# A four-layer cross-attention and expert kernel on one Trainium2 core: GpSimd normalises the next element's tokens and adds the output bias in three of the four attentions

## The chip, the cores and the metric

The kernel runs on one core of one Trainium2 chip. The metric is the device time of one execution in microseconds; lower is better. Engines are called as the profile calls them: PE (TensorE, with PEld for its weight loads), DVE (VectorE), ACT (ScalarE), POOL (GpSimd) and SP (SyncE, which here only issues DMAs).

## The reference

Four layers work on `x` of shape (4, 256, 128), with a context `ctx` of shape (4, 512, 128). Each layer adds a cross-attention and then a mixture of experts to the residual:

```python
x = x + xattn_0(ctx, layernorm(x), mask0, ...)   # 16 heads of 64; keys/values of layernorm(ctx) and of layernorm(layernorm(x)); no output bias
x = x + ffn_0(layernorm(x), ...)                 # 8 experts + 1 shared
x = x + xattn_1(layernorm(x), ctx, ctx, mask1)   # 16 heads of 8; ... @ Wo.T + bo
x = x + ffn_1(layernorm(x), ...)
x = x + xattn_2(ctx, layernorm(x), Wq)           # one head of 128, causal
x = x + ffn_2(layernorm(x), ...)
x = x + xattn_3(layernorm(x), ctx, ctx, mask3)   # 16 heads of 8, biases; ... @ Wo.T + bo
x = x + ffn_3(layernorm(x), ...)
```

`layernorm(x)` is `(x - mean) / sqrt(var + 1e-5)` over the 128 features of a token. All arithmetic is in float32.

## The kernel before, in words

The kernel is written as one hand-ordered program for each engine. The stages are called `a0, f0, a1, f1, a2, f2, a3, f3` (attention and mixture of each layer), and each runs over the four batch elements `r = 0..3`; `RUNS` is the list of the 32 pairs (stage, element). The engines meet only through semaphores. The residual `X` lies in SBUF as tiles of 128 tokens x 128 features, NT = 2 tiles for an element; an element's context has CT = 4 tiles.

**What is prepared ahead.** While an engine works on one element, it interleaves small steps for the next one (`after` or `(t, r + 1)` in the code). On DVE, `ready_spread` takes mean and variance of each token tile (`bn_stats` at L1246, `bn_aggr` at L1249). POOL's `ready_next` then computes `1/sqrt(var + eps)` in `root` (L481 and L484) and signals `rstd`. DVE's `ready_normed` waits for that and writes the normalised tiles `nrm` (`normed`, L1255, one `tensor_scalar` of 128x128 for each tile) and signals `normed` for each tile. PE turns the tiles in `turn_x` (L547, L554). For `a0` there are six tiles (four of context, two of tokens); the two token tiles are normalised a second time: DVE takes their spread again in `ready_normed`, POOL a second `root`, and DVE's `ready_normed_twice` normalises them again. That is eight `tensor_scalar` for an element of `a0` and two for one of the other stages.

**a0** (`attention_pairs`) goes over 16 pairs `m` of score tiles for each element. In a pair PE makes the scores (L628), turns the probabilities (L641) and multiplies them with the values (L665); DVE adds the mask and takes the maximum (`add_bias`, L1318, two for a pair) and copies turned probabilities (L1326); ACT takes the exponentials (L1011). PE's scores of a pair wait for DVE's two `add_bias` of the pair before. DVE's steps for the next element lie behind pair m = 4 (`ready_spread`), 6 (`ready_normed`), 7 (`ready_normed_twice`) and ahead of pair 9 (`ready_context`); PE's `turn_x` lies in pair 8.

**a1 and a3** (`attention`) go over 4 x 16 pairs `p`, with `r, i = divmod(p, 16)`: element and pair within it. Here PE makes two score tiles of 512 keys (L713), turns (L725) and multiplies (L752); DVE has two `add_bias` (L1397) and one `copy_turned` (L1406) for a pair; ACT two exponentials (L1062) and one copy (L1069). PE's scores of a pair wait again for both `add_bias` of the pair before. DVE's small steps lie behind the copy of a certain pair: `ready_spread` at i = 1, `add_output_bias(r - 1)` at i = 2 (L1428: `X += bo`, two `tensor_tensor` of 128x128, then a wait for its own result), `ready_normed` at i = 3, `add_output(r - 1)` at i = 13 (L1435: `X +=` the projected output). PE projects the values (`project`, L601) at i = 4. For the last element the output bias and the output are added behind the last pair. In a3 the mask of the next element (`mask_bias`, L1489) is made at i = 2 for the first three elements.

**POOL** does little: for each entry of `RUNS` it runs `ready_next` of the following entry. For `f1` this ends with a power of 0.5 (L504) that waits for DVE (`f1_r_mid`), and for `f2` with another one (L500). Each step waits in order, so what stands behind one on POOL starts only when it is through.

Of the kernel before, what the change touches and what calls it, by code (L numbers as in the profile page):

```python
# [14 lines left out]
ALU = mybir.AluOpType  # L15
# [21 lines left out]
ELEMENTS = 4  # L37
# [3 lines left out]
def build(nc, a, out):  # L41
# [12 lines left out]
    with ExitStack() as ctx:  # L54
# [112 lines left out]
        for t in PHASES:  # L167
            if t[0] == "a":
                names += [t + "_" + n for n in ("proj", "ev_dve", "ev_act", "qproj", "qm", "scores", "biased", "exped",
                                                "turned", "pt_dve", "y")]  # L170
                if t != "a2":
                    names += [t + "_" + n for n in ("pt_act", "av", "o_raw", "r", "oT")]
                    names += [t + "_" + n for n in (("linv", "qm_act") if t == "a0" else ("parted", "on", "oT_sb"))]
            else:
                names += [t + "_" + n for n in ("logits", "logit", "r_act", "comb", "up", "act", "down", "y_used")]
                names += ["f0_h"] if t == "f0" else [t + "_" + n for n in ("combT", "combT_sb", "b2", "r_mid")]
        names += ["f1_r_pool", "f2_sh", "f2_gl", "f2_e_stats", "f2_e_rstd"]
        s = {n: sem(n) for n in names}
        k_sent = [sem(f"k_sent{g}") for g in range(4)]
# [34 lines left out]
        def contracted(t, u):  # L214

            old = u - 24 // (KV0 // P)
            return old // ATT[t]["hpc"] + 1 if old >= 0 else 0

        def nth(t, r):
            return RUNS.index((t, r))  # L220

        def before(t, r, name):

            once = {"stats": NT, "rstd": 1, "normed": NT, "xT": NT, "xnT": 1, "x_done": NT}[name]
            more = {"stats": CT + NT, "rstd": 1, "normed": CT + NT, "xT": CT, "xnT": 1}.get(name, 0)
            return once * nth(t, r) + more * min(nth(t, r), ELEMENTS)
# [236 lines left out]
        def _(pool):  # L463
# [21 lines left out]

            n_pool = [0]

            def ready_next(t, r):

                n = before(t, r, "stats")  # L490
                if t == "a0":
                    pool.wait_ge(s["stats"], n + CT + NT)
                    root(mv[:], var_eps[:], rstd[:], s["rstd"])
                    n += CT + NT
                pool.wait_ge(s["stats"], n + NT)
                root(mv[:, CT:CT + NT, :], var_eps[:, CT:CT + NT], rstd[:, CT:CT + NT], s["rstd"])
                if t == "f2":

                    pool.wait_ge(s["f2_r_mid"], since(t, r, "r_mid") + 1)
                    nc.gpsimd.tensor_tensor(rt[3][:], euler[:], rt[1][:], ALU.pow).then_inc(s["f2_r_act"], 1)  # L500
                if t == "f1":

                    pool.wait_ge(s["f1_r_mid"], since(t, r, "r_mid") + 1)
                    nc.gpsimd.tensor_tensor(rt[3][:], rt[2][:], pos_half[:], ALU.pow).then_inc(s["f1_r_pool"], 1)  # L504

            ready_next(*RUNS[0])
            for n, (t, r) in enumerate(RUNS):
# [12 lines left out]
                                              wqkv[a_t][:, 0:2, :].rearrange("p w (c b i) -> p (w c) i b", i=8, b=2))                             .then_inc(s["w_ordered"], 1)  # L520
                if n + 1 < len(RUNS):
                    ready_next(*RUNS[n + 1])
                if t == "f2":
                    pool.wait_ge(s["f2_e_stats"], since(t, r, "e_stats") * NT + NT)
                    root(end_mv[:], end_var[:], end_rstd[:], s["f2_e_rstd"])
# [699 lines left out]
        def _(dve):  # L1225
# [3 lines left out]
            def link(ins):  # L1229

                step[0] += 1
                ins.then_inc(s["dve_step"], 1)
                dve.wait_ge(s["dve_step"], step[0])
# [33 lines left out]
            def ready_normed(t, r):  # L1267

                n, m = before(t, r, "rstd"), before(t, r, "normed")
                normed(token_tiles(t, r), n + 1)  # L1270
                if t == "a0":
                    dve.wait_ge(s["normed"], m + CT + NT)
                    spread(twice(CT))

            def ready_normed_twice(t, r):

                if t == "a0":
                    normed(twice(CT), before(t, r, "rstd") + 2)

            def ready_context(t, r):  # L1280
# [104 lines left out]
            def attention(t, after):  # L1385
# [33 lines left out]
                                    linv[:, hs, :].rearrange("p j (q o) -> p q j o", o=1).broadcast_to([P, NT, hpc, 8]),  # L1419
                                    ALU.mult).then_inc(s[t + "_oT"], 1)  # L1420

                def add_output_bias(r):

                    for k in range(NT):
                        if t == "a3" and k == 0:

                            dve.wait_ge(s["bo3"], 1)
                        ins = v.tensor_tensor(X[:, r, k, :], X[:, r, k, :], (bo3_all if t == "a3" else bo[t])[:], ALU.add)  # L1428
                    link(ins)

                def add_output(r, bank):

                    dve.wait_ge(s[t + "_y"], NT * (r + 1))
                    for k in range(NT):
                        v.tensor_tensor(X[:, r, k, :], X[:, r, k, :], ps[:, bank, S + P * k:S + P * k + P], ALU.add) \  # L1435
                            .then_inc(s["x_done"], 1)

                for p in range(ELEMENTS * PAIRS + 2):
# [10 lines left out]
                    c, k = divmod(p - per - 2, per)  # L1449
                    if c >= 0 and k == 3:  # L1450
                        normalize(c)
                    if 1 <= r < ELEMENTS and i == 2:
                        add_output_bias(r - 1)
                    if 1 <= r < ELEMENTS and i == 13:
                        add_output(r - 1, 7)
                    if r < ELEMENTS and i == 1:
# [7 lines left out]
                    if r == ELEMENTS - 1 and i == 12 and after[0] != "f1":  # L1464
                        ready_weights(*after)

                add_output_bias(ELEMENTS - 1)
                normalize(nch * ELEMENTS - 1)
                if after[0] == "f1":
                    ready_weights(*after)  # L1470
# [275 lines left out]
```

## Time and profile before

| | |
|---|---|
| Time, median of 3 runs | 1157.17 us (1156.27 to 1160.21) |
| Profiled execution | 1161.78 us, of which span 1160.0 us |
| Busy: PE / PEld | 1017.4 us (88%) / 786.4 us (68%) |
| Busy: DVE / ACT / POOL | 747.0 us (64%) / 663.9 us (57%) / 71.8 us (6%) |
| Stages on the span, us | a0 21 to 430, f0 to 527, a1 to 682, f1 to 738, a2 to 780, f2 to 909, a3 to 1065, f3 to 1160 |

The profile is of one execution, and its own time is 4.6 us above the median of the runs. The busy shares are means over stages with different limits: a stage must be read by itself. A duration of a DVE instruction overlaps the next one's start by some tenths of a microsecond, so the pace of a row of instructions is read from start to start.

### The profile page before, as it was taken

What the parts mean: (1) busy time and instruction counts of PE and PEld (TensorE: products, weight loads), DVE (VectorE), ACT (ScalarE), POOL (GpSimd) and SP (SyncE); (2) the same over time, 40 slices, a digit from 0 to 9 for tenths busy, and PEclk for the clock granted to TensorE, in tenths of its full rate; (3) what the DMA queues carried; (4) which work ended last, traced back from release to release, by engine and by line L of the source; (5) the groups of instructions that cost most, each with busy time, mean ns of one, the idle gap of its engine ahead of it and who ended that gap; (6) DMA issues with size and microseconds to landing.
All of it is one profiled execution on the core that took longest, in us unless ns stands there. A gap on an engine that the chain in (4) does not pass through costs nothing. (4 is left out here: it accounts for less than half of the span.)

```text
span 1160.0 us, 26605 instructions
## 1 busy us (share of the span) xinstructions
PE 1017.4 (88%) x10022; PEld 786.4 (68%) x10022; DVE 747.0 (64%) x2355; ACT 663.9 (57%) x1351; POOL 71.8 (6%) x109
## 2 busy tenths in 40 slices
PE   5989999998999989997888877789999678888998
PEld 2667567656756779985555556568988455556888
DVE  3587478558747756667999955543333699995232
ACT  1566366456736744437889854234444589885443
POOL 2000000000000010000000021111110000000000
PEclk9999999999999999997999997759999699999999
DMA  5330000000000000013321100000001221110000
GB/s 149 84 107 3 1 1 2 1 1 2 2 1 2 2 29 2 1 38 114 94 52 44 31 1 1 0 1 2 1 2 37 94 74 44 45 42 2 5 6 10
DMA packets 38140, 32.73 MB, mean 28 GB/s; under 512 B 11175, under 2 KB 29822, under 8 KB 37886
## 3 DMA queue, kind: packets, MB, share of 16 engines
q1 hardware_dynamic: 38014, 31.03, 9.7%
q8 instruction: 81, 1.33, 0.5%
q14 instruction: 45, 0.37, 0.1%
HBM read 17.89 MB, written 0.52 MB: 16 GB/s over the span
## 5 line engine op out<-in xcount | busy, mean ns | idle before, releaser
L1062 ACT ACTIVATE prob<-prob,negmax 128x512 f32<-128x512 f32 x256 | 171.6, 722 | 17.0 <-DVE negmax L1397 16.7
L902 PEld LDWEIGHTS ps<-big,vals 128*128 128x128 f32 x1184 | 144.7, 192 | 7.0 <-DVE vals L1613 3.1
L1318 DVE CUSTOM_DVE_ANT_0 prob<-ps,bias 128x768 f32<-128x768 f32 x128 | 121.2, 951 | 43.4 <-PE ps L628 43.2
L902 PE MATMUL ps<-big,vals 128*128 128x128 f32 x1184 | 146.7, 276 | 1.5 <-DVE vals L1613 1.4
L1397 DVE CUSTOM_DVE_ANT_0 prob<-ps,bias 128x512 f32<-128x512 f32 x192 | 124.7, 687 | 14.2 <-PE ps L713 11.2
L1188 ACT ACTIVATE vals<-ps,bup_f 128x256 f32<-128x256 f32 x244 | 101.9, 478 | 52.1 <-PE ps L863 51.8
L1011 ACT ACTIVATE prob<-prob,negmax 128x768 f32<-128x768 f32 x128 | 120.0, 937 | 15.1 <-DVE negmax L1318 9.3
L713 PE MATMUL ps<-kst,qst_m 64*128 64x512 f32 x256 | 69.0, 524 | 49.5 <-DVE negmax L1397 39.6
L863 PE MATMUL ps<-xnT,big 128*128 128x256 f32 x448 | 107.0, 384 | 5.9 <-ACT vals L1188 5.9
L1623 DVE SCALAR_TENSOR_TENSOR X<-ps,comb,X 128x128 f32<-128x128 f32 x192 | 57.5, 344 | 79.0 <-PE ps L902 76.3
L628 PE MATMUL ps<-keysT,qm 64*128 64x512 f32 (+1 forms) x512 | 98.9, 503 | 8.1 <-DVE qm L1303 2.9
L665 PE MATMUL ps<-probT,vals 128*64 128x128 f32 x1536 | 98.0, 277 | 2.8 <-DVE probT L1326 2.8
L725 PEld LDWEIGHTS ps<-ident,prob 64*128 64x128 f32 x2048 | 94.6, 146 | 7.9 <-issue 1.8
L1018 ACT COPY probT<-ps 128x384 f32<-128x384 f32 x128 | 61.4, 480 | 61.7 <-PE ps L641 61.0
L863 PEld LDWEIGHTS ps<-xnT,big 128*128 128x128 f32 x448 | 82.0, 192 | 18.1 <-ACT vals L1188 7.5
L1069 ACT COPY probT_heads<-ps 128x512 f32<-128x512 f32 x128 | 75.6, 590 | 30.0 <-PE ps L725 25.5
L725 PE MATMUL ps<-ident,prob 64*128 64x64 f32 x2048 | 92.6, 231 | 0.0
L713 PEld LDWEIGHTS ps<-kst,qst_m 64*128 64x128 f32 x256 | 28.7, 196 | 94.1 <-issue 86.8
L1406 DVE COPY probT_heads<-ps 128x512 f32<-128x512 f32 x128 | 87.8, 686 | 0.6 <-PE ps L725 0.5
L665 PEld LDWEIGHTS ps<-probT,vals 128*64 128x64 f32 x1536 | 82.6, 137 | 7.2 <-DVE probT L1326 3.2
L641 PEld LDWEIGHTS ps<-ident,prob 64*128 64x128 f32 x1536 | 65.0, 138 | 31.7 <-issue 18.4
L641 PE MATMUL ps<-ident,prob 64*128 64x64 f32 x1536 | 73.1, 226 | 13.7 <-issue 7.1
(192 smaller groups left out, 1439.4 us busy)
## 6 DMA issues: line engine op xcount, KB each, us to landing
kst<-k_parts SPq DMA_DIRECT2D x128, 64.0 KB, 2.1
qst_m<-q_parts SPq DMA_DIRECT2D x256, 16.0 KB, 1.8
big<-in_L_ffn_We_dram SPq DMA_DIRECT2D x2, 1024.0 KB, 7.5
big<-in_L_ffn_W_dram SPq DMA_DIRECT2D x2, 1024.0 KB, 8.1
ctx_tok<-in_ctx_dram SPq DMA_DIRECT2D x4, 256.0 KB, 3.3
wkv<-in_L_xattn_Wkv_dram SPq DMA_DIRECT2D x1, 1024.0 KB, 5.3
big<-in_L_ffn_We_dram SPq DMA_DIRECT2D x8, 128.0 KB, 5.4
big<-in_L_ffn_rw_dram SPq DMA_DIRECT2D x1, 1024.0 KB, 5.6
```

The source lines that it names most:

```text
L628: x = mm(ps[:, 2 * j + bank, 0:hi - lo], qm[d, c, P * qt:P * qt + P], keysT[d, c, lo:hi], start=True, stop=True)
L641: x = tr(ps[:, 4 + g, 64 * k:64 * k + 64], prob[q, u % 4, P * k:P * k + P], ident[q, q])
L665: x = mm(ps[rows * j:rows * j + rows, 6, P * qt:P * qt + P], vals[:, k, 64 * h:64 * h + 64], probT[:, turned_at(2 * m + j) + k, :], start= ...
L713: mm(ps[:, j, :], qst_m[d, h, P * qt:P * qt + P], kst[d, c, :], start=True, stop=True) \
L725: m = tr(ps[:, 2 + 2 * (p % 2) + g, n:n + 64], prob6[q, (2 * p + j) % 6, P * k:P * k + P], ident[q, q])
L863: m = mm(ps[:, u % 4, 0:S], w_up[t][:, e, P * c:P * c + P], xnT[:, r % 2, :], start=True, stop=True)
L902: m = mm(ps[:, 4 + n % 2, P * k:P * k + P], hT[:, u % 8 // 2, u % 2, P * k:P * k + P], w, start=(c == 0), stop=(c == nch - 1))
L1011: f(p, p, ACT.Exp, bias=negmax[:, u:u + 1], scale=-1.0, accum_out=lsum[:, h, qt:qt + 1]) \
L1062: f(p, p, ACT.Exp, bias=negmax[:, u % 32:u % 32 + 1], scale=-1.0).then_inc(s[t + "_exped"], 1)
L1188: f(h, ps[:, u % 4, 0:S], {"f1": ACT.Silu, "f2": ACT.Gelu, "f3": ACT.Relu}[t], bias=b_up[t][:, col:col + 1]).then_inc(s[t + "_act"], 1)
L1318: v.tensor_tensor_reduce(out=prob[:, u % 4, 0:nk], in0=sc, in1=bias0[:], scale=-scale, scalar=NEVER, op0=ALU.add, op1=ALU.min, accum_out=n ...
L1397: v.tensor_tensor_reduce(out=prob6[:, u % 6, :], in0=ps[:, u % 2, :], in1=bias, scale=-scale, scalar=NEVER, op0=ALU.add, op1=ALU.min, accu ...
```

## The change

For elements 1 to 3 of a0, a1 and a3, POOL normalises the token tiles (and, in a0, the context tiles, and the token tiles a second time) right behind its `root`; DVE's `ready_normed` skips them, but in a0 still waits for the six `normed` signals before it takes the second spread. The first element of each stage and all elements of the other stages stay with DVE. DVE's `add_output_bias` goes away: in a1 and a3 POOL adds the bias to `X[:, r]` behind `ready_next` of the following entry, two `tensor_tensor` for an element, and DVE's `add_output` waits for each of them (`a1_x_biased`, `a3_x_biased`). No DMA is added, removed or moved.

```diff
+        def pool_normed(t, r):
+            return t in ("a0", "a1", "a3") and r > 0
...
+            def normed(tiles, n_rstd):
+                pool.wait_ge(s["rstd"], n_rstd)
+                for k, x in tiles:
+                    nc.gpsimd.tensor_scalar(nrm[:, k, :], x, mv[:, k, 0:1], rstd[:, k:k + 1], ALU.subtract, ALU.mult) \
+                        .then_inc(s["normed"], 1)
+
             def ready_next(t, r):
-                n = before(t, r, "stats")
+                n, n_rstd = before(t, r, "stats"), before(t, r, "rstd")
+                own = [(CT + k, X[:, r, k, :]) for k in range(NT)]
                 if t == "a0":
                     pool.wait_ge(s["stats"], n + CT + NT)
                     root(mv[:], var_eps[:], rstd[:], s["rstd"])
                     n += CT + NT
+                    n_rstd += 1
+                    if pool_normed(t, r):
+                        normed([(k, ctx_tok[:, r % 2, k, :]) for k in range(CT)] + own, n_rstd)
+                        own = [(k, nrm[:, k, :]) for k in range(CT, CT + NT)]
                 pool.wait_ge(s["stats"], n + NT)
                 root(mv[:, CT:CT + NT, :], var_eps[:, CT:CT + NT], rstd[:, CT:CT + NT], s["rstd"])
+                if pool_normed(t, r):
+                    normed(own, n_rstd + 1)
...
                 if n + 1 < len(RUNS):
                     ready_next(*RUNS[n + 1])
+                if t in ("a1", "a3"):
+                    pool.wait_ge(s["normed"], before(t, r, "normed") + NT)
+                    for k in range(NT):
+                        if t == "a3" and (r, k) == (0, 0):
+                            pool.wait_ge(s["bo3"], 1)
+                        nc.gpsimd.tensor_tensor(X[:, r, k, :], X[:, r, k, :], (bo3_all if t == "a3" else bo[t])[:], ALU.add) \
+                            .then_inc(s[t + "_x_biased"], 1)
...
             def ready_normed(t, r):
                 n, m = before(t, r, "rstd"), before(t, r, "normed")
-                normed(token_tiles(t, r), n + 1)
+                if not pool_normed(t, r):
+                    normed(token_tiles(t, r), n + 1)
                 if t == "a0":
                     dve.wait_ge(s["normed"], m + CT + NT)
                     spread(twice(CT))
 
             def ready_normed_twice(t, r):
-                if t == "a0":
+                if t == "a0" and not pool_normed(t, r):
                     normed(twice(CT), before(t, r, "rstd") + 2)
...
-                def add_output_bias(r):
-                    for k in range(NT):
-                        if t == "a3" and k == 0:
-                            dve.wait_ge(s["bo3"], 1)
-                        ins = v.tensor_tensor(X[:, r, k, :], X[:, r, k, :], (bo3_all if t == "a3" else bo[t])[:], ALU.add)
-                    link(ins)
-
                 def add_output(r, bank):
                     dve.wait_ge(s[t + "_y"], NT * (r + 1))
                     for k in range(NT):
+                        dve.wait_ge(s[t + "_x_biased"], NT * r + k + 1)
                         v.tensor_tensor(X[:, r, k, :], X[:, r, k, :], ps[:, bank, S + P * k:S + P * k + P], ALU.add) \
                             .then_inc(s["x_done"], 1)
...
-                    if 1 <= r < ELEMENTS and i == 2:
-                        add_output_bias(r - 1)
...
-                add_output_bias(ELEMENTS - 1)
                 normalize(nch * ELEMENTS - 1)
                 if after[0] == "f1":
                     ready_weights(*after)
```

## Rows read from the trace of the kernel before

**Rows 1.** The page: busy time and share; granted PE clock in 40 slices.
```profile
PE 1017.4 (88%) x10022; PEld 786.4 (68%) x10022; DVE 747.0 (64%) x2355; ACT 663.9 (57%) x1351; POOL 71.8 (6%) x109
...
PEclk9999999999999999997999997759999699999999
```

**Rows 2.** Busy time by stretch: length, PE, PEld, DVE, ACT, POOL, clock, DMA, GB/s.
```profile
527.00:543.00 16.00, 11.03 (x112) 7.92 (x112) 13.08 (x39) 11.06 (x19) 0.94 (x2) 0.57 0.14 29
21.00:430.00 409.00, 375.95 (x4098) 270.76 (x4097) 269.33 (x694) 237.60 (x500) 10.07 (x15) 1.00 0.06 15
527.00:682.00 155.00, 126.10 (x1784) 86.41 (x1784) 138.54 (x411) 130.36 (x233) 6.64 (x9) 0.93 0.22 62
909.00:1065.00 156.00, 125.61 (x1780) 85.73 (x1781) 141.78 (x424) 128.30 (x230) 3.75 (x8) 0.93 0.20 54
```

**Rows 3.** Timeline of DVE, a0, element 0, pairs 6 and 7: start, us, instruction, [idle before].
```profile
66.81 0.96 DVE L1318 CUSTOM_DVE_ANT_0 prob<-ps,bias 128x768 f32<-128x768 f32 x1 [0.74 <-PE ps L628]
...
70.14 1.11 DVE L1255 TENSOR_SCALAR nrm<-ctx_tok,mv,rstd 128x128 f32<-128x128 f32 x4
71.17 0.60 DVE L1255 TENSOR_SCALAR nrm<-X,mv,rstd 128x128 f32<-128x128 f32 x2
71.80 0.49 DVE L1246 BATCH_NORM_STATS2 stats<-nrm 128x6 f32<-128x128 f32 x2
72.32 0.25 DVE L1249 BATCH_NORM_AGGREGATE mv<-stats 128x2 f32<-128x6 f32 x2
72.48 0.93 DVE L1318 CUSTOM_DVE_ANT_0 prob<-ps,bias 128x768 f32<-128x768 f32 x1
...
76.47 0.96 DVE L1318 CUSTOM_DVE_ANT_0 prob<-ps,bias 128x768 f32<-128x768 f32 x1 [0.23 <-PE ps L628]
```

**Rows 4.** Timeline of DVE, a0, element 3, pairs 4 and 5.
```profile
366.31 0.96 DVE L1318 CUSTOM_DVE_ANT_0 prob<-ps,bias 128x768 f32<-128x768 f32 x1 [0.49 <-PE ps L628]
...
369.60 0.48 DVE L1246 BATCH_NORM_STATS2 stats<-X 128x6 f32<-128x128 f32 x2
...
370.32 0.96 DVE L1318 CUSTOM_DVE_ANT_0 prob<-ps,bias 128x768 f32<-128x768 f32 x1
...
374.42 0.96 DVE L1318 CUSTOM_DVE_ANT_0 prob<-ps,bias 128x768 f32<-128x768 f32 x1 [0.50 <-PE ps L628]
```

**Rows 5.** POOL: one timeline row, and groups by shape (busy us, mean ns).
```profile
63.33 1.35 POOL L484 TENSOR_TENSOR rstd<-var_eps,neg_half 128x6 f32<-128x6 f32 x1
...
L481 POOL TENSOR_SCALAR var_eps<-mv 128x2 f32<-128x2 f32 x32 | 7.1, 222 | 580.4 <-DVE mv L1249 580.4
L481 POOL TENSOR_SCALAR var_eps<-mv 128x6 f32<-128x6 f32 x4 | 1.0, 249 | 237.1 <-DVE mv L1249 237.1
L519 POOL COPY wkv<-wqkv_a 128x256 f32<-128x256 f32 x2 | 0.8, 449 | 0.0
L467 POOL TENSOR_SCALAR_AFFINE_SELECT ident<-ident 128x128 f32<-128x128 f32 x1 | 0.3, 293 | 0.2 <-POOL neg_half L465 0.2
```

**Rows 6.** Timeline of DVE, a1 and a3, element 1: the steps at i = 2 and 3.
```profile
571.53 0.48 DVE L1428 TENSOR_TENSOR X<-X,bo_a 128x128 f32<-128x128 f32 x2
...
573.88 0.60 DVE L1255 TENSOR_SCALAR nrm<-X,mv,rstd 128x128 f32<-128x128 f32 x2
...
954.60 0.43 DVE L1489 TENSOR_SCALAR bias<-mask_u 128x512 f32<-128x512 uint8 x1
```

**Rows 7.** Timeline of PE, a1, element 1: scores of pairs 4 and 5.
```profile
573.50 0.51 PE L713 MATMUL ps<-kst,qst_m 64*128 64x512 f32 x2 [0.35 <-DVE negmax L1397]
...
575.84 0.50 PE L713 MATMUL ps<-kst,qst_m 64*128 64x512 f32 x2 [0.25 <-DVE negmax L1397]
```

**Rows 8.** Timeline of POOL and DVE, end of a1.
```profile
678.34 2.90 POOL L504 TENSOR_TENSOR rt<-rt,pos_half 128x16 f32<-128x16 f32 x1 [36.48 <-DVE rt L1573]
...
681.48 0.48 DVE L1435 TENSOR_TENSOR X<-X,ps 128x128 f32<-128x128 f32 x2
682.00 0.61 DVE L1623 SCALAR_TENSOR_TENSOR X<-ps,comb,X 128x128 f32<-128x128 f32 x2
```

More of the change, by code:

```diff
@@ L176, in build @@
                 names += ["f0_h"] if t == "f0" else [t + "_" + n for n in ("combT", "combT_sb", "b2", "r_mid")]
+        names += ["a1_x_biased", "a3_x_biased"]
         names += ["f1_r_pool", "f2_sh", "f2_gl", "f2_e_stats", "f2_e_rstd"]
```

## The prediction

> **What bounds the kernel now.** I read the page first: PE is busy for 88% of the span and DVE for 64% [rows 1]. Such means don't say what DVE's time is worth, so I split the span by stage. In a0 PE is busy 376 of 409 us and DVE only 269 (66%): a0 belongs to PE. In a1 and a3 DVE is busy 139 of 155 and 142 of 156 us (89 and 91%), PE 126, ACT 130 and 128 [rows 2]: here DVE leads, with PE and ACT close behind. Then I read DVE's timeline pair by pair, since its small steps for the next element come in bursts, and PE's next scores need both `add_bias` behind a burst. What a step costs is therefore not its own duration but how far it pushes PE's next scores, and that is what the reader is to see in the rows.
>
> In a0, pair 6 of element 0 carries the longest burst: six `normed` from 70.14 to 71.80 and the second spread from 71.80 to 72.48. The pair lasts 72.48 - 66.81 = 5.67 us [rows 3]. Element 3 serves as the control, since the stage that follows it (f0) has no context: its pair 4 carries just two `bn_stats` and two `bn_aggr` behind the copies, from 369.60 to 370.32, and lasts 370.32 - 366.31 = 4.01 us [rows 4]. That is the burst that pair 6 of elements 0 to 2 has left when the six `normed` are gone. So a burst of 0.72 us is free in a0, and one of 2.34 costs 1.66.
>
> **The change part by part.**
>
> *a0, six `normed` of pair 6, elements 1 to 3 prepared during 0 to 2.* The pair falls from 5.67 to 4.01 us, 1.66 less. The pair behind it gives a little back: behind the long burst it took 76.47 - 72.48 = 3.99 us [rows 3], behind the short one 374.42 - 370.32 = 4.10 [rows 4]. Net 1.55 us, three times: 4.65 us.
>
> *a0, two second `normed` of pair 7.* DVE sat idle for 0.23 us behind them until PE's scores came [rows 3]. They lie in that shade already: 0.
>
> *The new wait of DVE in pair 6.* DVE now waits there for POOL's six tiles. Behind it on DVE stand the second spread and the `add_bias` on which PE's next scores hang. POOL's root ends at 63.33 + 1.35 = 64.68 [rows 5], DVE reaches the place at 70.14 [rows 3]. POOL has 5.46 us for six tiles, so the wait is empty up to 5.46 / 6 = 0.91 us for a tile.
>
> *What a tile costs on POOL.* No row shows POOL with this operation on 128x128, so I bound it. From below: `affine_select` on 128x128 took 0.293 us, and a copy of 128x256 0.449 [rows 5]. From above: POOL's own `tensor_scalar` took 222 ns for 2 elements and 249 for 6, thus 6.75 ns for each further element, which would be 0.249 + 122 x 0.00675 = 1.07 us for 128 [rows 5]. The copy is nearer, for it has a full tile's length where the small ones may show only a step in their set-up. I take 0.40 us for `tensor_scalar` and, since it reads 256 elements as that copy does, 0.45 for `tensor_tensor`. Six tiles then end near 67.1, 3 us ahead of DVE. After the second spread POOL has one more root, at most the 0.25 + 1.35 us of the first [rows 5], and two tiles, 2.4 us in all, and PE needs these only in pair 8, behind the whole of pair 7 (3.99 us); covered. If this cover is gone, DVE's wait goes to the end of the pair one for one.
>
> *a1 and a3, the bias at i = 2, elements 1 to 3.* DVE loses two `tensor_tensor`, 0.48 us [rows 6], and the wait for their result. But only PE's wait for DVE can be taken back: 0.35 us ahead of the next scores [rows 7]. The same happens six times (three elements, two stages): 6 x 0.35 = 2.1 us.
>
> *a1 and a3, `normed` at i = 3.* Two instructions, 0.60 us [rows 6]. PE waits 0.25 us for DVE ahead of the scores behind it, as it has the projection of the values in between [rows 7]. It is moved for the elements prepared during 0, 1 and 2. During element 0 PE runs at a granted clock of 0.57 [rows 2], which is mostly the lower level of 1.2 GHz, and sets the pair by itself, so I count 0 there; four remain: 4 x 0.25 = 1.0 us. POOL has it ready early: root (1.6 us at most) and two tiles after the spread of i = 1, and PE turns them at i = 5.
>
> *The output bias on POOL.* For elements 0 to 2 POOL adds it behind `ready_next` of the next element, about i = 3 to 4, and DVE needs it ten pairs later: hidden, 0. For element 3 of a3 `ready_next(f3, 0)` is one root at i = 1: hidden too. For element 3 of a1 it is not: in POOL's queue stands `ready_next(f1, 0)`, which ends with the power (L504). It runs from 678.34 to 681.24, and DVE's two `add_output` start at 681.48, `add_expert` at 682.00 [rows 8]. POOL's two additions now start only at about 681.27 and end at 681.72 and 682.17, so DVE's second addition starts at 682.17 in place of 681.7. Late by 2 x 0.45 - 0.40 = 0.5 us; behind it on DVE are f1's first additions and the spread of its next element, for which PE and POOL wait, so I count it in full: -0.5 us. DVE's old addition of this bias lay in idle time and gives nothing. With POOL's operation at 0.293 the loss is 0.2, at 1.07 it is 1.74.
>
> In a sentence of its own, the Trainium skill (GPSIMD Engine Reference, Performance versus the Vector engine) holds elementwise additions to be about twice as slow on GpSimd as on VectorE, 1.96 times for 2048 elements, and advises against moving them. No row here shows such an addition on POOL; on DVE's 0.24 us for one (half of the 0.48 [rows 6]) this is an estimate of 0.47 us, by which the last term would be 0.54, and six tiles would end well inside DVE's time; the row's upper price of 1.07 speaks against it.
>
> **The sum.** 4.65 + 2.1 + 1.0 - 0.5 = 7.25 us. The profiled execution took 1161.78 us and would take 1154.5; its time stands 4.6 above the median of the runs, so the median goes from 1157.17 to 1149.9, 0.63% less. Less than 0.3% (3.5 us) is about what a measurement of this kernel can't tell from no change.
>
> **Rivals.**
>
> *POOL at its upper price (chance 0.10).* With 1.07 us a tile the six take 6.42, 0.96 more than the cover. As the 0.72 burst of the control has just the room it needs, I let the wait count in full: a0 gives 3 x (1.55 - 0.96) = 1.8; with 3.1 from a1 and a3 and -1.74 at the end of a1 the sum is 3.2, the time 1154. For it speaks the slope of `tensor_scalar`, against it the copy [rows 5].
>
> *POOL slower still: the same wait turns the sign (0.06).* Per tile d the sum is 3 x (1.55 - (6d - 5.46)) + 3.1 - (2d - 0.4) = 24.5 - 20d. It is zero at d = 1.23 us and beyond 0.3% slower from 1.40. At 1.5 us the time is 1163. For it: the power took 1.35 us for six elements of a row [rows 5], so POOL can be very slow for an operation. Against it: two operations by two per-token numbers are no power, and `tensor_scalar` on six took 0.249.
>
> *POOL and DVE get in each other's way in SBUF (0.10).* The place is a3, i = 2, where DVE's `mask_bias` of 0.43 us [rows 6] would run while POOL normalises and adds. If it waits for the rest of POOL's four instructions, from 954.1 to about 955.2, this costs 1.1 us, three times: 3.3, time 1153. In a0 POOL's tiles run from 64.7 to 67.1 beside DVE's copies from PSUM; in the rows of before nothing of this size ran on POOL beside DVE, so they neither show nor exclude it. The Trainium skill (SBUF — State Buffer, Who interferes with whom) has this as an exclusive lock of a shared port pair, which a DVE instruction takes in a two-port mode or with two SBUF inputs; by that page, the mask would wait and the copies from PSUM would not.
>
> *The gain is swallowed (0.12).* PE's granted clock falls to half in several stretches (slices 24, 26, 27, 31 [rows 1], and the start of a1 [rows 2]). If one more stretch like the 16 us at a1's start (clock 0.57) came where PE is the bound, PE would lose 16 x 0.43 = 6.9 us there, nearly the sum. Or ACT, busy 84% of a1 [rows 2], takes over the wait that DVE leaves. Time within 3.5 us of 1157. For it: the clock is an outcome of what PE did before, which every step here shifts. Against it: a0 held 1.00 with these very stalls in it [rows 2], and loses some.
>
> **How the numbers follow.** My forecast as worked out has a chance of 0.62, with a range of its own from 1146 to 1152.5 (a1 and a3 give between 1.5 us and DVE's whole removed time there, 6 x 0.48 + 4 x 0.60 = 5.3, and the runs of the kernel before spread by 0.3%). Faster by over 0.3%: the forecast, the collision, half of the upper price: 0.62 + 0.10 + 0.05 = 0.77. Within 0.3%: the other half and the swallowed gain, 0.17. Slower: 0.06. The range is 1145.5 to 1156: above it lie part of the swallowed gain and the slow POOL, about 0.13; below it little.
>
> **What would show it.** In a0, elements 0 to 2, pair 6 lasts 4.0 us in place of 5.67 and pair 7 4.1; element to element becomes 1.55 us shorter. POOL's 128x128 `tensor_scalar` show 0.3 to 0.5 us from start to start, and DVE shows no idle time before the `bn_stats` of pair 6. In a1 and a3 the scores of a pair behind i = 2 come 0.35 us sooner, and those behind i = 3 0.25 sooner: the two starts that stand 2.34 us apart in [rows 7] come about 2.1 apart. At the end of a1 DVE's second L1435 waits for POOL by about 0.5 us. DVE's busy time falls by the 52 instructions moved (36 of `normed`, 16 of the bias), some 14 us by their pace from start to start (36 x 0.28 and 16 x 0.24). The prediction would be wrong if DVE stands idle in pair 6 until POOL's last tile, if pair 6 stays above 4.5 us with POOL long done, or if f1 starts more than 1.5 us late against the last pair of a1.

## The result, and the profile after

The changed kernel took 1155.72 us (median of 20 runs, 1150.63 to 1158.13), the kernel before 1161.49 us (median of 20 runs on the same chip, 1156.27 to 1165.50; its first three gave the 1157.17 shown above). The ratio of the two is 0.9947, with a 95% interval from 0.9934 to 0.9959: 0.53% faster, 6.1 us, between 4.8 and 7.7. Predicted were 7.25 us, 0.63%. The profiled execution took 1152.57 us with a span of 1150.8, against 1161.78 and 1160.0: 9.2 us less in this pair of profiles, more than the 6.1 of the runs (the two medians by themselves are 5.8 apart). Where the other 3 come from is a part of what follows.

The page after, the lines that answer to [rows 1], and the stretches that answer to [rows 2] (the same columns: length, PE, PEld, DVE, ACT, POOL, clock, DMA, GB/s):

```profile
PE 1013.8 (88%) x10022; PEld 783.4 (68%) x10022; DVE 735.5 (64%) x2303; ACT 662.8 (58%) x1351; POOL 107.6 (9%) x161
...
PEclk9999999999999999997999996889999699999999
```

```profile
21.00:425.00 404.00, 375.03 (x4095) 269.65 (x4093) 262.20 (x668) 238.34 (x500) 27.98 (x39) 1.00 0.06 15
522.00:676.00 154.00, 124.78 (x1780) 84.88 (x1778) 135.80 (x396) 129.43 (x233) 13.73 (x21) 0.94 0.23 63
902.00:1056.00 154.00, 126.48 (x1780) 86.19 (x1779) 138.08 (x406) 127.78 (x231) 12.62 (x22) 0.92 0.20 55
527.00:543.00 16.00, 14.10 (x161) 10.05 (x162) 12.62 (x35) 11.89 (x22) 3.37 (x6) 0.58 0.37 110
```

The reader is to see that 52 instructions went from DVE (2355 to 2303) to POOL (109 to 161). DVE's busy time fell by 11.5 us, from 747.0, and POOL's rose by 35.8, from 71.8: the same work costs POOL three times as much, and the kernel is still faster, because POOL has room for it. The stage a0 is now 1.2% shorter and holds the clock 1.00, as before.

DVE in a0, element 0, the pairs of [rows 3]:

```profile
67.49 0.96 DVE L1346 CUSTOM_DVE_ANT_0 prob<-ps,bias 128x768 f32<-128x768 f32 x1 [0.74 <-PE ps L655]
...
70.82 0.48 DVE L1273 BATCH_NORM_STATS2 stats<-nrm 128x6 f32<-128x128 f32 x2
...
71.51 0.96 DVE L1346 CUSTOM_DVE_ANT_0 prob<-ps,bias 128x768 f32<-128x768 f32 x1
...
75.60 0.96 DVE L1346 CUSTOM_DVE_ANT_0 prob<-ps,bias 128x768 f32<-128x768 f32 x1 [0.50 <-PE ps L655]
```

Pair 6 lasts 71.51 - 67.49 = 4.02 us in place of 5.67, pair 7 lasts 4.09 in place of 3.99, and no idle time stands ahead of the `bn_stats`. POOL at the same place, and POOL's new groups by shape (busy us, mean ns):

```profile
64.00 1.34 POOL L489 TENSOR_TENSOR rstd<-var_eps,neg_half 128x6 f32<-128x6 f32 x1
65.45 3.14 POOL L497 TENSOR_SCALAR nrm<-ctx_tok,mv,rstd 128x128 f32<-128x128 f32 x4
68.57 1.57 POOL L497 TENSOR_SCALAR nrm<-X,mv,rstd 128x128 f32<-128x128 f32 x2
```

```profile
L497 POOL TENSOR_SCALAR nrm<-ctx_tok,mv,rstd 128x128 f32<-128x128 f32 x12 | 9.4, 796 | 0.3
...
L548 POOL TENSOR_TENSOR X<-X,bo_a 128x128 f32<-128x128 f32 x8 | 3.5, 458 | 0.0
```

A tile of `normed` costs POOL 0.79 us, twice the 0.40 of the prediction; an addition costs 0.46, where 0.45 was taken. The six tiles end at 68.57 + 1.57 = 70.14, and DVE comes for them at 70.82: 0.68 us to spare, where the prediction had 3.

PE in a1, the scores of pairs 4 and 5, which answer to [rows 7], here in element 2, as the clock was low just ahead of them in element 1:

```profile
604.58 0.50 PE L740 MATMUL ps<-kst,qst_m 64*128 64x512 f32 x2
606.59 0.50 PE L740 MATMUL ps<-kst,qst_m 64*128 64x512 f32 x2
```

The two starts that stood 2.34 us apart stand 606.59 - 604.58 = 2.01 apart, and PE's waits of 0.35 and 0.25 us for DVE ahead of pairs 4 and 5 are gone. In element 1 the same starts stand 571.90 - 569.89 = 2.01 apart.

The end of a1, POOL and DVE, which answers to [rows 8]:

```profile
673.34 2.90 POOL L523 TENSOR_TENSOR rt<-rt,pos_half 128x16 f32<-128x16 f32 x1 [36.03 <-DVE rt L1590]
676.21 0.86 POOL L548 TENSOR_TENSOR X<-X,bo_a 128x128 f32<-128x128 f32 x2
676.28 0.41 DVE L1596 TENSOR_TENSOR comb<-rt 128x16 f32<-128x16 f32 x1 [3.01 <-POOL rt L523]
676.79 0.60 DVE L1455 TENSOR_TENSOR X<-X,ps 128x128 f32<-128x128 f32 x2
677.43 0.61 DVE L1640 SCALAR_TENSOR_TENSOR X<-ps,comb,X 128x128 f32<-128x128 f32 x2
```

From the start of `comb` (the weights of f1's experts) to the first `add_expert` (L1640 here, L1623 before) it is 677.43 - 676.28 = 1.15 us. Before, `comb` began at 681.27, and `add_expert` at 682.00 [rows 8]: 0.73. Lost: 0.42.

```profile
681.27 0.18 DVE L1579 TENSOR_TENSOR comb<-rt 128x16 f32<-128x16 f32 x1 [3.01 <-POOL rt L504]
```

**Lengths by stage.** The first `add_bias` on DVE of an element to that of the next, in us. "a1 sum" and "a3 sum" each run over the four elements, the last of them up to the stage's last `add_bias`; "f1, f2" runs from the last pairs of a1 to a3's first `add_bias`.

| kernel | a0 e0 | a0 e1 | a0 e2 | a1 sum | f1, f2 | a3 sum |
|---|---|---|---|---|---|---|
| before | 102.83 | 102.83 | 102.84 | 142.27 | 240.92 | 143.75 |
| changed | 101.26 | 101.26 | 101.27 | 141.33 | 237.20 | 143.25 |
| changed, second profile (full_again) | 101.26 | 101.26 | 101.26 | 140.81 | 240.97 | 143.18 |

a0 gives 3 x 1.57 = 4.7 us in either profile. The stretch f1, f2, in which no instruction was changed, gives 3.7 us in one profile and nothing in the other. It is PE's clock: over the first 100 us behind a1 the granted clock was 0.73 before, 0.73 in the second profile of the same changed kernel, and 0.80 in the first. The stretches behind a1: before, full_again, changed (the seventh number is the clock):

```profile
685.00:785.00 100.00, 77.91 (x344) 61.27 (x344) 51.30 (x230) 37.08 (x78) 18.65 (x20) 0.73 0.00 1
```

```profile
685.00:785.00 100.00, 79.49 (x355) 63.16 (x353) 49.83 (x220) 35.86 (x74) 19.10 (x20) 0.73 0.00 1
```

```profile
681.00:781.00 100.00, 77.71 (x377) 62.96 (x378) 52.21 (x233) 37.16 (x78) 19.06 (x20) 0.80 0.00 1
```

So 3.7 of the 9.2 us between the two profiled executions belong to no part of the change.

**Times at one clock.** Each run has the mean granted clock of its execution beside its time, and the two go together: the runs of the kernel before span 1156.11 us at 0.964 to 1167.15 us, and their median moved from 1157.17 in the first three to 1161.49 in 20. I fitted one straight line to 63 runs of the kernel before and 96 of the changed kernel and of the experiments (all but six_more_tiles), with an offset for each kernel and one slope for all: 0.56 us for each 0.001 of mean clock, and a scatter of 1.1 us about it. The offsets against the kernel before, with 95% intervals of the fit:

| kernel | runs | us at one clock | ratio of the runs (95%) |
|---|---|---|---|
| changed | 20 | -6.2 ± 0.6 | 0.9947 (0.9934 to 0.9959) |
| full_again | 12 | -6.5 ± 0.7 | 0.9945 (0.9925 to 0.9965) |
| a0_only | 12 | -3.7 ± 0.7 | 0.9965 (0.9941 to 0.9989) |
| a1_a3_only | 12 | -2.5 ± 0.7 | 0.9952 (0.9926 to 0.9979) |
| bias_ahead | 12 | -6.5 ± 0.7 | 0.9946 (0.9923 to 0.9969) |
| two_more_tiles | 10 | -2.9 ± 0.7 | 0.9977 (0.9962 to 0.9991) |
| heads_too | 10 | -7.1 ± 0.7 | 0.9933 (0.9913 to 0.9954) |
| turn_apart | 6 | -11.6 ± 0.9 | 0.9912 (0.9881 to 0.9942) |

The offset tells what a kernel's instructions are worth; the ratio has the clock that its runs happened to get in it. A part of the clock may be the kernel's own doing, and then the offset leaves it out: one such stretch, in a3, is shown further down. The 63 runs are those beside the experiments, on three chips. The clocks of the 20 that ran beside the changed kernel are not known, so its own offset may compare different chips; full_again, whose offset is -6.5, has 35 of the 63 from its own chip.

### The profile page after: what moved, and what is told of

It reads as the page before. It is cut to its first block and busy times, and to the rows that moved or that the text cites. A ratio compares the mean times of both kernels' runs of the same rounds, so it can differ in the third digit from the quotient of the medians.

```text
span 1150.8 us, 26609 instructions
## 1 busy us (share of the span) xinstructions
PE 1013.8 (88%) x10022; PEld 783.4 (68%) x10022; DVE 735.5 (64%) x2303; ACT 662.8 (58%) x1351; POOL 107.6 (9%) x161
## 5 line engine op out<-in xcount | busy, mean ns | idle before, releaser
L1640 DVE SCALAR_TENSOR_TENSOR X<-ps,comb,X 128x128 f32<-128x128 f32 x192 | 57.5, 344 | 80.9 <-PE ps L929 78.2
```

## The experiments

### The parts by themselves: a0_only and a1_a3_only

In each, one part of the change is undone:

```diff
 def pool_normed(t, r):
-    return t in ("a0", "a1", "a3") and r > 0
+    return t == "a0" and r > 0            # a0_only; the output bias back on DVE
+    return t in ("a1", "a3") and r > 0    # a1_a3_only
```

> Only a0's normalising moves to POOL; a1 and a3 keep their normalising and output bias on DVE. Theory (a0 carries most of the gain): pair 6 of elements 0 to 2 lasts 4.0 us instead of 5.67, three times 1.55 to 1.6 net, 4.7 us less than the kernel before, ratio about 0.996. Rival (the gain of the full change comes mostly from a1 and a3, where DVE leads): under 1.5 us less.

> Only a1's and a3's part moves to POOL (normalising and output bias); a0 keeps all on DVE. Theory: pairs at i = 2 get 0.4 us shorter six times, pairs at i = 3 some 0.3 net four times, less 0.4 at the end of a1: 2.5 to 3 us on the clock's full speed, of which stretches at half clock may hide one or two; ratio 0.998 to 0.999. Rival: the wait goes to ACT or PE in full and nothing is left, ratio 1.000.

a0_only took 1157.93 us beside 1162.91 of the kernel before on the same chip. Its a0 elements last 101.29, 101.25 and 101.25 us, so the 4.7 us are there in the trace; its a1 and a3 together are 0.6 us longer than before (286.61 against 286.02) with the old code in them. a1_a3_only took 1155.93 us, and its a0 elements last 102.85, 102.84 and 102.83. By its ratio it would be worth as much as a0, 5.6 us, twice what had been expected; but its runs had a mean clock of 0.953 to 0.972, up to 0.005 above any of the kernel before. At one clock it is worth 2.5 us, and the two parts add up: 3.7 + 2.5 = 6.2, the whole change, within the 1 us or so that such a sum is known to. Its profile shows more than was expected: a1 and a3 together are 4.3 us shorter than before, 1.5 of which lie in the first element of a1 (35.43 against 36.97). How the clock got higher in some of its runs stays open.

### The bias and the normalisation in a1 and a3: bias_only and normed_only

```diff
 def pool_normed(t, r):
-    return t in ("a0", "a1", "a3") and r > 0
+    return False                          # bias_only
```

normed_only keeps `pool_normed` and puts `add_output_bias` back on DVE, at i = 2 and behind the last pair.

> Only the output bias moves to POOL; all normalising stays on DVE. Theory: the pairs at i = 2 last 1.95 us without and 2.3 with the mask, the pairs at i = 3 stay at 2.34, and a1's end is late by 0.4 us as in the full change. Rival (the gain at i = 2 is given back at i = 3): pair 3 grows.

> Only the normalising moves to POOL, in a0, a1 and a3; the output bias stays on DVE. Theory: the pairs at i = 3 last 1.96 us in elements 1 and 2 with 0.08 given back at i = 4, the pairs at i = 2 stay at 2.32 (2.78 with the mask), a1's end keeps 0.73 us from the start of comb to f1's first addition, and a0 elements are 1.57 us shorter. Rival: without the bias's gain in front, PE's wait for DVE at i = 3 is smaller and nothing is gained.

With one run each (1162.21 and 1161.03 us), these are read by their pairs. In bias_only the pair at i = 2 lasts 1.92 to 1.93 us (2.32 before), but 2.51 in a1's last element, where the clock was low; with the mask behind it it lasts 2.36 (before 2.78 in a3), and i = 3 stays at 2.34; elements of a0 stay at 102.9, and the end of a1 has 1.16 us, beside 1.15 in the changed kernel. In normed_only i = 2 stays at 2.32, i = 3 falls to 1.95 to 1.97 (2.34 before), and i = 4 rises to 2.03 to 2.05 (1.96 before). So in a1 the bias is worth 0.39 us a time and the normalisation 0.38 less 0.08, thus 0.30, each in its own place and apart from the other. At the end of a1 normed_only has 0.99 us where 0.73 was expected: `comb` and the two additions behind it are as before, but DVE then waits 0.30 us for PE, whose clock was low there.

normed_only also shows DVE and POOL in SBUF at once. DVE, and under it POOL, in a3, element 1:

```profile
952.19 0.48 DVE L1448 TENSOR_TENSOR X<-X,bo_all 128x128 f32<-128x128 f32 x2
952.71 0.56 DVE L1509 TENSOR_SCALAR bias<-mask_u 128x512 f32<-128x512 uint8 x1
...
951.71 1.71 POOL L497 TENSOR_SCALAR nrm<-X,mv,rstd 128x128 f32<-128x128 f32 x2
```

The mask took 0.56 us in place of 0.43, and POOL's two tiles 1.71 in place of 1.57. Here i = 2 lasts 2.91 us, 0.13 more than before, where 2.78 had been expected. In bias_only the mask of the same place took 0.53 us, beside POOL's additions. So in a3 the two parts are not apart: by themselves they give 0.42 and -0.13 us at i = 2 of element 1, and together, where the mask keeps its 0.42 us, 2.78 - 2.25 = 0.53.

### The bias ahead of the next start: bias_ahead, with full_again beside it

For a1's last element POOL adds the output bias before it begins `ready_next(f1, 0)`, in place of behind it. full_again is the changed kernel itself, run on this chip.

```diff
+                if (t, r) == ("a1", ELEMENTS - 1):
+                    output_bias(t, r)
                 if n + 1 < len(RUNS):
                     ready_next(*RUNS[n + 1])
-                if t in ("a1", "a3"):
-                    ...
+                if t in ("a1", "a3") and (t, r) != ("a1", ELEMENTS - 1):
+                    output_bias(t, r)
```

> The full change once more, beside the parts on one chip. If parts add up: 4.7 + 1 to 2.5 us under the kernel before, ratio 0.994 to 0.995. The stretches of half clock outside a0 may lie elsewhere than in the first profile and give or take up to 4 us in one execution.

> The full change, but POOL adds a1's last output bias ahead of the step that waits for f1's router instead of behind it. Theory: DVE's second addition at the end of a1 waits for POOL no longer, the stretch from the end of the power on POOL to f1's first addition falls from 1.15 us back to 0.73, and the time is 0.4 us under the full change's, too little for the runs to tell. Rival: something else follows right behind, and the stretch stays at 1.15.

bias_ahead took 1155.64 us, full_again 1155.66. POOL and DVE at the end of a1 in bias_ahead:

```profile
672.89 2.90 POOL L523 TENSOR_TENSOR rt<-rt,pos_half 128x16 f32<-128x16 f32 x1 [36.00 <-DVE rt L1595]
...
675.83 0.18 DVE L1601 TENSOR_TENSOR comb<-rt 128x16 f32<-128x16 f32 x1 [3.01 <-POOL rt L523]
676.04 0.48 DVE L1460 TENSOR_TENSOR X<-X,ps 128x128 f32<-128x128 f32 x2
676.56 0.61 DVE L1645 SCALAR_TENSOR_TENSOR X<-ps,comb,X 128x128 f32<-128x128 f32 x2
```

The stretch is back to 676.56 - 675.83 = 0.73 us, as before the change, against 1.15 in the changed kernel. The rows settle the place of the loss. In the time, 0.4 us lie below what the runs can tell (the offsets differ by 0.0, each known to 0.7). They also show what the loss was made of. The prediction put all of it on the second addition waiting. In fact `comb` itself, 0.18 us here, took 0.41 while POOL's first addition ran (676.21 to about 676.65): 0.23 us of the 0.42 came from there, and 0.12 from the pair of L1455 (0.60 against 0.48), whose second addition waited for POOL's second. In a1_a3_only and bias_only, which have POOL's additions in the same place, `comb` took 0.42 us too.

The Trainium skill (SBUF — State Buffer, Who interferes with whom) has a DVE instruction with two SBUF inputs contend with a GpSimd instruction that reads SBUF; this trace agrees, with 0.41 beside 0.18 us.

### Filling POOL's cover: two_more_tiles and six_more_tiles

POOL computes two (or six) tiles that nobody reads, ahead of the `normed` of a0.

```diff
                     n_rstd += 1
                     if pool_normed(t, r):
+                        for k in range(2):       # or 6
+                            nc.gpsimd.tensor_scalar(spare[:, k % 2, :], X[:, r, k % NT, :], mv[...], rstd[...], ...)
                         normed([(k, ctx_tok[:, r % 2, k, :]) for k in range(CT)] + own, n_rstd)
```

> The full change with two more 128x128 normalisations on POOL (into a spare tile nobody reads) ahead of the six of each a0 element. Theory (POOL's time up to DVE's arrival in pair 6 is cover, 5.4 us of it, and 0.79 us a tile fills it to 0.91): eight tiles end 6.4 us after the root, 1.0 us behind DVE's arrival; DVE idles 0.9 to 1.0 us ahead of the second spread in pair 6, the pair lasts 4.9 to 5.0 us, and the kernel loses 3 x 0.9 = 2.8 us against the full change. Rival (the room is larger, since the burst left has slack of its own): pair 6 stays at 4.0.

> The full change with six more normalisations on POOL (into two spare tiles) ahead of the six of each a0 element, as if a tile cost 1.6 us. Theory: twelve tiles end about 9.7 us after the root, 4.3 behind DVE's arrival; pair 6 lasts about 8.3 us, and a0 as a whole is 3 x 4.3 = 12.9 us longer than in the full change, so the kernel is 6 to 7 us slower than the one before: the sign turns as the prediction's formula has it. Rival (ACT and PE have work in hand for part of it): under 8 us longer.

two_more_tiles took 1159.22 us (before on this chip 1162.79). DVE, then POOL, of its element 0:

```profile
71.03 0.49 DVE L1279 BATCH_NORM_STATS2 stats<-nrm 128x6 f32<-128x128 f32 x2 [0.95 <-POOL nrm L498]
...
64.62 1.59 POOL L513 TENSOR_SCALAR spare<-X,mv,rstd 128x128 f32<-128x128 f32 x2
66.19 3.12 POOL L498 TENSOR_SCALAR nrm<-ctx_tok,mv,rstd 128x128 f32<-128x128 f32 x4
69.29 1.71 POOL L498 TENSOR_SCALAR nrm<-X,mv,rstd 128x128 f32<-128x128 f32 x2
```

From the first of POOL's tiles to DVE's arrival (71.03 - 0.95 = 70.08) it is 5.46 us here, and the eight tiles take 71.00 - 64.62 = 6.38: 0.92 us more, and DVE waits 0.95. Taken from the changed kernel, two tiles of 1.59 us less the 0.68 to spare would be 0.91. Pair 6 lasts 5.07 us, and an element 0.97 to 1.14 more (102.23, 102.40, 102.23). At one clock the kernel loses 6.5 - 2.9 = 3.6 us against full_again; the trace has 3.1. So the wait does go to the end nearly one for one, and the 0.68 is the margin to within 0.1 us.

six_more_tiles took 1176.02 us, ratio 1.0138 (1.0108 to 1.0169): the sign is turned, and the 6 to 7 us expected were 13 by the medians. DVE stood idle for 3.80 us in each of the three elements:

```profile
74.35 0.48 DVE L1281 BATCH_NORM_STATS2 stats<-nrm 128x6 f32<-128x128 f32 x2 [3.80 <-POOL nrm L498]
```

```profile
75.00:82.00 7.00, 5.44 (x42) 4.01 (x44) 4.81 (x13) 3.62 (x8) 2.54 (x4) 0.52 0.23 68
```

The elements last 107.43, 106.87 and 107.79 us, thus 18.3 us more in all than in the changed kernel, where the three waits by themselves are 3 x 3.80 = 11.4. The window below the row shows where the rest lies: behind the hole PE's granted clock is 0.52 from 75 to 82 us, in a stage that had held 1.00 in every other kernel. Pair 7 lasts 5.35 us in place of 4.09, and pair 8 up to 7.32 in place of 6.12. In element 1 the low stretch is about half as long, and its pair 8 lasts 6.25. So these waits were paid about 1.6 times (18.3 / 11.4), the ones of 0.95 us about once. My expectation missed this part.

### What the change left over: heads_too and turn_apart

heads_too is bias_ahead, and POOL also normalises the tokens of the experts' first elements behind a1 and a3, the one `normed` at i = 3 that the change leaves on DVE. turn_apart adds to that a split of PE's turning of a0's next element: the context's tiles stay in pair 8, and the tokens' tiles go to pair 9, ACT's step behind them from m = 9 to m = 10.

```diff
 def pool_normed(t, r):
-    return t in ("a0", "a1", "a3") and r > 0
+    return t in ("a0", "a1", "a3") and r > 0 or (t, r) in (("f1", 0), ("f3", 0))
```

```diff
-                        turn_x(*after)
+                        turn_x(*after, part="context" if after[0] == "a0" else None)
+                    if m == 9 and after[0] == "a0":
+                        turn_x(*after, part="tokens")
```

> The full change with a1's last bias ahead (as in bias_ahead) and with POOL also normalising the first element of f1 and of f3, which DVE does at i = 3 of the last element of a1 and a3. Theory (what the moved normalising gave at i = 3 of elements 1 and 2, 0.3 us net, is to be had here too): pair 3 of element 3 falls from 2.34 to 1.96 with 0.08 given back, twice; 0.6 us less than bias_ahead, about 1.0 less than the full change, 7 less than the kernel before, ratio 0.994. Rival: POOL's 1.6 us for two tiles come too late for PE's turn at i = 5, and the pairs 5 grow.

> heads_too with one step more in a0: PE turns the next element's context tiles in pair 8 as before but its token tiles one pair later, and ACT's copy of them follows in pair 10; so PE no longer stands in pair 8 until DVE has scaled the context (1.26 us of idle in the profile of before, and the pair 6.15 us long). Theory: pair 8 falls to 4.9 or below and pair 9 grows by at most 0.5, so 0.8 to 1.3 us for each of three elements, 2.4 to 3.9 in all, ratio 0.990 to 0.992. Rival: the wait moves to pair 9 unchanged, since DVE scales the context at its start, and nothing is gained.

heads_too took 1154.11 us beside 1162.02. In the last element of a1 and of a3, i = 3 lasts 1.96 us where it had stayed at 2.34 in the changed kernel, and i = 4 2.03: 0.3 us each. At one clock it stands 0.6 us below bias_ahead, which the fit can't tell from nothing. turn_apart took 1151.59 us, ratio 0.9912 (0.9881 to 0.9942), the fastest of all: 0.9% below the kernel before, 4.1 us below the changed kernel by their medians, 5.4 at one clock, of which the rows account for 4.6 (3.6 in a0, and 0.6 and 0.4 by the steps of heads_too and bias_ahead). What it removes is a wait of PE in pair 8, the same in the kernel before and after. The changed kernel:

```profile
77.84 0.66 PE L574 MATMUL ps<-ident,nrm 128*128 128x128 f32 x4
79.76 0.44 PE L581 MATMUL ps<-ident,nrm 128*128 128x128 f32 x2 [1.26 <-DVE kvT L1316]
```

and turn_apart:

```profile
78.36 0.66 PE L579 MATMUL ps<-ident,nrm 128*128 128x128 f32 x4
78.95 1.56 PE L663 MATMUL ps<-keysT,qm 64*128 64x512 f32 x8
...
83.16 0.44 PE L589 MATMUL ps<-ident,nrm 128*128 128x128 f32 x2
```

In the first, PE turns the context, waits 1.26 us for DVE's copy (`kvT`) to free the bank, and turns the tokens, all ahead of the next scores. In the second the scores come between. Pair 8 falls from 6.12 to 4.42 us and pair 9 grows from 4.07 to 4.58. The elements of a0 last 100.07 us, 1.19 less each, 3.6 in all.

## Why the prediction was right, and where its sizes were off

- **What bounds.** Right. In a0 a burst on DVE costs what pushes PE's next scores; the control from element 3 [rows 4] gave 4.01 and 4.10 us for pairs 6 and 7, and they came out at 4.02 and 4.09.
- **a0, 4.65 us.** The trace shows 3 x 1.57 = 4.7 in the changed kernel and in a0_only. In the times of a0_only 3.7 ± 0.7 arrive at one clock; its a1 and a3 were 0.6 us longer with unchanged code, which explains most of the difference in that one profile, and nothing shows why they should be.
- **POOL's price, 0.40 us a tile.** Missed by a factor of two: 0.79. The choice went by the copy [rows 5], since it had a full tile's length, and put the slope of POOL's small `tensor_scalar` aside; the truth lies between the two bounds, 0.293 and 1.07, and nearer the upper one. The miss cost nothing only because 0.79 is still under the threshold, 0.91 us a tile, that was worked out beside it; by the price that was taken, that is luck. Measured, the threshold is (70.82 - 65.45) / 6 = 0.90. The kernel came within 0.68 us of a new wait, and the two experiments with more tiles show that the rival stood at the right place: past it DVE waits, and the loss reaches the end.
- **POOL's addition, 0.45 us.** 0.46. The Trainium skill (GPSIMD Engine Reference, Performance versus the Vector engine) has such additions about twice as slow there as on VectorE, and 0.46 us beside DVE's 0.24 is 1.9 times, so the trace agrees. For the `normed`, no addition, the factor is 2.8 (0.79 beside 0.28).
- **The bias at i = 2, 6 x 0.35 us.** By the pairs 0.39 in a1; where the mask follows in a3, 0.42 by the bias alone and 0.53 with the normalisation gone too (element 1). A little low; why a pair gives more than PE's wait for DVE stays open.
- **`normed` at i = 3, 4 x 0.25 us.** By the pairs 0.30.
- **The end of a1, -0.5 us.** 0.42, and bias_ahead takes it back in the rows. The place and the size were right, the make-up was not: 0.5 us of waiting by the second addition was forecast, and its part is 0.12, where 0.23 is `comb`, slower beside POOL's addition. That the total comes so near is luck.
- **a1 and a3 together, 3.1 us.** By their pairs at full clock they would give more: 1.7 in a1 and 2.1 in a3 (0.39 or 0.53 at i = 2 of elements 1 to 3, and 0.30 at i = 3 of elements 1 and 2). The sums of the table give 1.4 and 2.0 us for both in the two profiles. The rest went in other places. In a1 these are mostly not the same from one execution to the next. Element 0, over a third of it at the lower clock, was 0.4 and 0.6 us longer than before; over the eight profiles with the same instructions there it lasts from 35.43 to 37.61 us (36.97 before). In the changed kernel the pair at i = 2 of a1's element 1 lasted 2.55 us, with the clock low at 564, and in full_again 1.93. Only one recurs: the pair at i = 1 of element 3 lasts 3.18 us in both (2.88 before), as DVE stands idle for 0.21 us ahead of its `bn_stats`, and the trace shows nothing that it waits for. In a3 both profiles lose the same at the same places. The changed kernel, then the two places of a3 in full_again, then the place of the first of them in the kernel before:

```profile
564.00:568.00 4.00, 3.68 (x38) 2.03 (x36) 3.69 (x14) 3.17 (x6) 1.75 (x4) 0.57 0.14 37
...
976.00:982.00 6.00, 5.47 (x72) 3.37 (x71) 5.50 (x20) 4.32 (x9) 2.96 (x5) 0.72 0.22 57
1033.00:1040.00 7.00, 5.72 (x72) 3.77 (x72) 5.98 (x19) 4.94 (x9) 0.00 (x0) 0.76 0.01 2
...
980.00:986.00 6.00, 5.64 (x70) 3.36 (x70) 5.51 (x20) 4.32 (x8) 3.41 (x6) 0.72 0.23 57
1037.00:1044.00 7.00, 5.75 (x73) 3.79 (x73) 5.96 (x19) 5.38 (x11) 0.00 (x0) 0.76 0.01 2
...
977.00:986.00 9.00, 7.17 (x121) 5.06 (x117) 8.82 (x27) 8.34 (x17) 0.00 (x0) 1.00 0.19 48
```

  At the first place, in element 2, the pair at i = 2 lasts 2.64 us in both, where element 1 has 2.25, and the one at i = 5 lasts 2.53 in place of 2.20, at full clock, and its cause stays open. At the second, in element 3, the pair at i = 11 lasts 2.79 and 2.77 us in place of 1.96. These 0.4, 0.3 and 0.8 us are what a3 lacks: it gave 0.5 and 0.6 of its 2.1. The low clock in element 2 shows in all eight profiles that have a3's bias and a3's normalisation both on POOL, and in none of the other four (before, a0_only, bias_only, normed_only). It comes with the change; what makes the clock fall there stays open. The one in element 3 shows in seven profiles, bias_only and normed_only among them, and is not in a1_a3_only, heads_too and turn_apart; the kernel before has one 4.5 us sooner in that element, where its pair keeps its length.

- **The sum, 7.25 us.** 6.1 by the ratio, 6.2 ± 0.6 at one clock. With a0 as its rows have it, 4.7, a1 and a3 at some 1.4 to 2.0 and the end of a1 at -0.4, the profiles' own sum is 5.7 to 6.3. The term that was sized too big is that of a1 and a3, as it came out in whole stages: the prediction allowed for a low clock at one place (a1's start), and it shows up at several. Some of them move from execution to execution, and one comes with the change itself.
- **The time, 1149.9 us.** 5.8 us below the 1155.72 measured, 4.3 of which are the kernel before itself, whose median rose from 1157.17 over three runs to 1161.49 over 20. The range from 1145.5 to 1156 held it by 0.3 us; the narrower one that the forecast claimed for itself, 1146 to 1152.5, did not. From 1161.49 the same sum would have given 1154.2. That the outer range held owes more to its width than to the sum.
- **The rivals.** *POOL at its upper price* and *slower still*: no, by 0.11 us a tile. *In each other's way in SBUF*: it happened, but cost nothing where I had put it. POOL and DVE in a3, element 1:

```profile
945.42 0.42 DVE L1506 TENSOR_SCALAR bias<-mask_u 128x512 f32<-128x512 uint8 x1
...
944.94 1.82 POOL L497 TENSOR_SCALAR nrm<-X,mv,rstd 128x128 f32<-128x128 f32 x2
```

  The mask began in the middle of POOL's first tile, did not wait for it, against what the rival says, and kept its 0.42 us; POOL's two tiles took 1.82 in place of 1.57, off the path. On DVE, in the changed kernel, `comb` at the end of a1 was slowed. *The gain is swallowed*: in part, by the lower clock in a1 and a3, as above.
- **DVE's busy time, -14 us.** -11.5. The estimate took the instructions' distance from start to start, and busy time merges what overlaps; whether this is the whole difference stays open.

## What to carry to other kernels

Work out the threshold of a wait (here 0.9 us a tile) beside the price that you believe: the price was off by two, the threshold by 0.01, and it was the threshold that decided. Find a control in the same trace, an element that lacks the work in question; it gave the length of two pairs to 0.01 us. Look in a second profile of the same kernel for what recurs: the low clock in a3 did, and it took most of what the change had to give there. Of the difference between two profiled executions, take out first what lies in stages that the change does not touch: here it was 3.7 of 9.2 us, and the mean granted clock beside each run's time told the same of the runs.

## What the runs showed of the hardware that was not expected

- POOL's `tensor_scalar` with two numbers for each partition took 0.79 us on 128x128 of float32, its `tensor_tensor` on the same shape, with two full inputs, 0.46. The operation with less to read is the slower one.
- With POOL and DVE both in SBUF, the delays were small and fell on either: on POOL (1.82 in place of 1.57 for two tiles), on DVE's mask (0.56 in place of 0.43 in normed_only, 0.53 in bias_only) or on `comb` (0.41 in place of 0.18). What decides between them was not tried.
- A wait of DVE of 3.8 us, which left PE idle for most of it in a stage that PE filled before, was followed by some 7 us at a granted clock of 0.52 in two of three cases and by half of that in the third; the three cost 1.6 times their length. A wait of 0.95 us cost about its own length.
- A fall of the clock can belong to a kernel and not to an execution: in a3's element 2 it came in all eight profiles of kernels with both parts of a3 on POOL, and in none of the four others.
- Executions of one kernel differ in mean granted clock (0.951 to 0.967 for the kernel before), and their times follow at 0.56 us for each 0.001.
